# Attention steps, rope product and output projection of a transformer layer on eight cores: another order

### Which function is being tuned?

```python
xn = layernorm(x)                                   # x: 4 x 2048 x 2048
# attention, H = 16 heads, 128 plain + 64 rope columns each
nq  = rmsnorm(xn @ w_cq);   q_nope, q_rope = nq @ w_dq_nope, nq @ w_dq_rope
nkv = rmsnorm(xn @ w_ckv);  k_nope, v = nkv @ w_dk_nope, nkv @ w_dv
v = v / sqrt(H * 128);      k_rope = xn @ w_k_rope  # one for all heads
q, k = concat(q_nope, rope(q_rope)), concat(k_nope, rope(k_rope))
probs = softmax(causal(q @ k.T / sqrt(192)))
s = (probs @ v) @ w_proj                            # 2048 x 2048
# feed-forward, 2048 -> 8192 -> 2048, on the same xn
g = silu(gelu(clip(round((xn @ W1.T) / 0.1)) * 0.1) @ W2.T)
x = x + s * g
```

### What does the change do?

In attention, step 4, 5 and 6 compute one, one and two quarters of the next head's keys, and step 7 none; the value product of the first group of query tiles moves from step 6 to step 7. DVE computes the low part of step u-1 after the row maxima of step u. The second rope matmul uses all 128 rows. The stores of attention's results are issued in steps 1 and 4 of the next head.

The projection's first 16 weight pieces are loaded, cast and split in heads 14 and 15, and the results of heads 0 to 7 and 12 to 14 are loaded back in head 15. PE begins the projection with heads in the order PO: for query tiles 2 to 7 ahead of the last value products PV(15, 1, ·), then tiles 1 and 0, then head 15. From piece 18 on the subtraction is DVE's (`pr_low`), and POOL only issues the casts. The last column tile goes tile by tile. The rings of g, x and y tiles have 8 places, not 4.

```diff
+    PO = [0, 1, 2, 3, 4, 5, 6, 7, 12, 13, 14, 8, 9, 10, 11, 15]
...
-        WJ.append((w_pr_d[n // 16, n % 16], wf_b(len(WJ)), pr_w(n, 0), pr_w(n, 1)))
+        WJ.append((w_pr_d[n // 16, PO[n % 16]], wf_b(len(WJ)), pr_w(n, 0), pr_w(n, 1)))
 
     def wload(e, k):
 
-        if k >= 2:
+        if k >= J_PR + 20:
+            e.wait_ge(pr_lo, k - J_PR - 19)
+        elif k >= 2:
...
+
+    def pr_low(e, n):
+
+        k = J_PR + n
+        e.wait_ge(wf_ld[k % 2], 16 * (k // 2 + 1))
+        e.wait_ge(wh_ld[k % 4], 16 * (k // 4 + 1))
+        e.tensor_tensor(WJ[k][3], WJ[k][1], WJ[k][2], ALU.subtract).then_inc(pr_lo, 1)
...
-        if i >= 4 and h + 1 < H:
-            return [(True, h + 1, i - 4, 4 + 8 * h + i)]
+        if 4 <= i < 7 and h + 1 < H:
+            return [(True, h + 1, j, 8 + 8 * h + j) for j in ((0,), (1,), (2, 3))[i - 4]]
...
             return [(h - 1, 1, i - 2)]
-        if i == 6:
+        if i == 7:
             return [(h, 0, 0), (h, 0, 1)]
...
+        def o_load(h):
+            e.wait_ge(o_out[0], 32 * (h + 1))
+            e.wait_ge(o_out[1], 32 * (h + 1))
+            for lo in range(2):
+                e.dma_start(out=o_t(h, lo, 0, 1024), in_=o_d[lo, h]).then_inc(o_ld[h], 16)
...
                     wload(e, J_KV + 2 * h + 5)
+                if h >= 14:
+                    wload(e, J_PR + 8 * (h - 14) + i)
+                if h == 15 and i == 2:
+                    e.wait_ge(kv_mm, 4 + 8 * 15 + 4)
+                if h == 15 and i >= 2:
+                    for ho in ((0, 1), (2, 3), (4, 5), (6, 7), (12, 13), (14,))[i - 2]:
+                        o_load(ho)
...
-        for h in range(H):
-            if h == 0:
-                e.wait_ge(kv_mm, 4 + 8 * 15 + 4)
-                for n in range(15, 18):
-                    wload(e, J_PR + n)
-            e.wait_ge(o_out[0], 32 * (h + 1))
-            e.wait_ge(o_out[1], 32 * (h + 1))
-            if h < 15:
-                wload(e, J_PR + h)
-        e.wait_ge(s_mm, CH[-1])
+        e.wait_ge(pv_mm, 31)
+        for h in range(8, 12):
+            o_load(h)
+        for n in range(16, 18):
+            wload(e, J_PR + n)
+        e.wait_ge(pv_mm, 32)
+        o_load(15)
...
-        for o in range(4):
+        for o in range(8):
         for nt in range(4):
-            for n in range(26 + 16 * nt, min(64, 26 + 16 * (nt + 1))):
+            for n in range(26 if nt == 0 else 20 + 16 * nt, min(64, 36 + 16 * nt)):
                 wload(e, J_PR + n)
...
+        def piece(n):
+            if n == 10:
+                e.wait_ge(s_mm, CH[8 * 15])
+            if n == 14:
+                e.wait_ge(pv_mm, 30)
+            if n == 18:
+                e.wait_ge(s_mm, CH[-1])
+            if n == 22:
+                e.wait_ge(pv_mm, 32)
+            if n >= 26:
+                piece_done(e, n - 26)
+            if n >= 22:
+                e.wait_ge(pr_lo, n - 21)
+            wcast(e, J_PR + n)
...
                 e.tensor_scalar_mul(ph_t(u, 0, 0, n), p_t(u, 0, n), rc_t(u)).then_inc(p_hi, 1)
-                if i == 3 and h:
+                if i == 1 and h:
+                    o_store(h - 1, 0)
+                if i == 4 and h:
...
-                if i == 7:
-                    o_store(h, 0)
+                if h >= 14:
+                    n = 8 * (h - 14) + i
+                    piece(n)
+                    if n:
+                        wlow(e, J_PR + n - 1)
...
-        wlow(e, J_PR + 17)
-        for n in range(18, 26):
-            piece(n)
-            wlow(e, J_PR + n)
         for nt in range(4):
-            for n in range(26 + 16 * nt, min(64, 26 + 16 * (nt + 1))):
+            for n in range(18 if nt == 0 else 20 + 16 * nt, min(64, 36 + 16 * nt)):
                 piece(n)
-                wlow(e, J_PR + n)
             for tt in range(8):
                 o = 8 * nt + tt
                 e.wait_ge(ym_d, o + 1)
...
                 qh, ql = q_t(h, 0, 128 * i, 128), q_t(h, 1, 128 * i, 128)
                 e.matmul(o, qh, k_t(h, 0, k0, w), start=True, stop=False)
                 e.matmul(o, ql, k_t(h, 0, k0, w), start=False, stop=False)
                 e.matmul(o, qh, k_t(h, 1, k0, w), start=False, stop=False)
                 e.matmul(o, qr_t(h, 128 * i, 128), krr(0, k0, w), start=False, stop=False)
-                last = (k0 % 1024) + w == 128 * (i + 1)
-                i_ = e.matmul(o, qr_t(h, 128 * i, 128, r0, r0 + 64), krr(1, k0, w, r0, r0 + 64),
-                              start=False, stop=not last)
+                i_ = e.matmul(o, qr_t(h, 128 * i, 128), krr(1, k0, w), start=False, stop=not last)
                 if last:
                     m = 0 if k0 < 1024 else 1 + i % 2
...
+        def PJ(nt, kc, tt):
+            n, h = 16 * nt + kc, PO[kc]
+            o = banks[tt][:, 0:512]
+            oh, ol = o_t(h, 0, 128 * tt, 128), o_t(h, 1, 128 * tt, 128)
+            e.matmul(o, oh, pr_w(n, 0), start=(kc == 0), stop=False)
+            e.matmul(o, ol, pr_w(n, 0), start=False, stop=False)
+            i = e.matmul(o, oh, pr_w(n, 1), start=False, stop=(kc == 15))
+            if kc == 15:
+                i.then_inc(p_mm, 1)
+            return i
+
+        def p_wait(n):
+            if n < 18:
+                e.wait_ge(wsub, J_PR + n + 1)
+            else:
+                e.wait_ge(pr_lo, n - 17)
+
+        e.wait_ge(e_d, CH[-1])
+        e.wait_ge(kv_lo, 4 + 8 * 15 + 4)
+        for kc in range(15):
+            p_wait(kc)
+            e.wait_ge(o_ld[PO[kc]], 32)
+            for tt in range(2, 8):
+                PJ(0, kc, tt)
         PV(15, 1, 0)
         PV(15, 1, 1)
-
-        e.wait_ge(e_d, CH[-1])
-        e.wait_ge(kv_lo, 4 + 8 * 15 + 4)
+        for kc in range(15):
+            PJ(0, kc, 1)
         e.wait_ge(o_lo, 32)
-        for nt in range(4):
+        for kc in range(15):
+            PJ(0, kc, 0).then_inc(pr_kc, 1)
+        p_wait(15)
+        e.wait_ge(o_ld[15], 32)
+        for tt in range(8):
+            PJ(0, 15, tt)
+        for nt in range(1, 3):
             for kc in range(16):
-                n = 16 * nt + kc
-                e.wait_ge(wsub, J_PR + n + 1)
-                if nt == 0:
-                    e.wait_ge(o_ld[kc], 32)
+                p_wait(16 * nt + kc)
                 for tt in range(8):
-                    if nt and kc == 0:
+                    if kc == 0:
                         e.wait_ge(ym_d, 8 * (nt - 1) + tt + 1)
-                    o = banks[tt][:, 0:512]
-                    oh, ol = o_t(kc, 0, 128 * tt, 128), o_t(kc, 1, 128 * tt, 128)
-                    e.matmul(o, oh, pr_w(n, 0), start=(kc == 0), stop=False)
-                    e.matmul(o, ol, pr_w(n, 0), start=False, stop=False)
-                    i = e.matmul(o, oh, pr_w(n, 1), start=False, stop=(kc == 15))
-                    if kc == 15:
-                        i.then_inc(p_mm, 1)
+                    i = PJ(nt, kc, tt)
                 if kc < 15:
                     i.then_inc(pr_kc, 1)
+        for tt in range(8):
+            e.wait_ge(ym_d, 16 + tt + 1)
+            for kc in range(16):
+                if tt == 0:
+                    p_wait(48 + kc)
+                PJ(3, kc, tt)
 
 
     def vector_prog(e):
...
                 row_max(u)
+                if u:
+                    p_low(u - 1)
                 denom(u)
                 for item in kv_items(h, i):
                     kv_low(item)
                 for ph, g, half in pv_steps(h, i):
                     if half:
                         o_low(ph, g)
-                p_low(u)
+        p_low(127)
...
+        for nt in range(4):
+            for n in range(18 if nt == 0 else 20 + 16 * nt, min(64, 36 + 16 * nt)):
+                pr_low(e, n)
+            for tt in range(8):
+                o = 8 * nt + tt
+                e.wait_ge(p_mm, o + 1)
+                e.wait_ge(gx_ld[o % 8], 32 * (nt + 1))
+                if nt:
+                    e.wait_ge(y_out[o % 8], 16 * nt)
+                e.tensor_mul(y_t(o), banks[o % 8][:, 0:512], gt(o)).then_inc(ym_d, 1)
```

More of the change, by code:

```diff
@@ L136, in build_program @@
     PW = [17408 + 512 * i for i in range(6)] + [33280 + 512 * i for i in range(4)] + \
-        [25088 + 512 * i for i in range(8)] + [20480 + 512 * i for i in range(8)]
+        [25088 + 512 * i for i in range(4)] + [20480 + 512 * i for i in range(4)] + \
+        [27136 + 512 * i for i in range(4)] + [22528 + 512 * i for i in range(4)]
+    PO = [0, 1, 2, 3, 4, 5, 6, 7, 12, 13, 14, 8, 9, 10, 11, 15]
+    OT = [XN + 1024 * h for h in range(8)] + [Z + 1024 * h for h in range(4)] + \
+        [XN + 13312, XN + 10240, XN + 11264, Z + 8192]
     pr_w = lambda n, lo, c0=0, w=512: b(2 * (Z + PW[n % 26]) + 512 * lo + c0, w)
[L139 to L142, removed]
+    o_t = lambda h, lo, c0, n: b(2 * OT[h] + 1024 * lo + c0, n)
+    gt = lambda o: f(Z + 4096 + 512 * (o % 8), 512)
+    xr = lambda o: f(Z + 9216 + 512 * (o % 8), 512)
+    y_t = lambda o: f(Z + 13312 + 512 * (o % 8) if o % 8 < 6 else XN + 8192 + 512 * (o % 8 - 6), 512)
```

(56 more changed lines are left out.)

### Where does the old version spend its time?

The page is one execution under the profiler, slowest core; times in us unless marked ns, Lnnn a source line. Parts: engine busy times, 40 slices in busy tenths (PEclk is TensorE's granted clock), DMA queues, the critical chain, the costliest instruction groups (busy, mean ns, idle before and its releaser), DMA issues.

```text
span 4452.1 us, 57977 instructions; the slowest of 8 cores (4430.2 to 4452.1 us)
## 1 busy us (share of the span) xinstructions
PE 4010.3 (90%) x21972; PEld 2005.6 (45%) x21972; DVE 1343.6 (30%) x2375; ACT 674.1 (15%) x1494; POOL 1147.9 (26%) x944
## 2 busy tenths in 40 slices
PE   6899999999999999999999998888878788864687
PEld 5774444444444444444444444444434354421333
DVE  4431022223333333333333333444444444410000
ACT  3321111111000000000000013222222222200000
POOL 3013333321111111111111111444444444343321
PEclk9999999999999999999999999898989999987898
DMA  6213344442222222222222224454445444464432
GB/s 179 75 52 77 73 106 108 108 87 40 40 39 38 38 38 38 38 38 38 39 40 40 40 62 134 88 98 83 96 85 98 87 92 89 80 167 108 118 91 89
DMA packets 423808, 342.33 MB, mean 77 GB/s; under 512 B 325104, under 2 KB 343536, under 8 KB 421488
## 3 DMA queue, kind: packets, MB, share of 16 engines
q1 hardware_dynamic: 370768, 214.35, 20.0%
q0 software_dynamic: 52768, 124.29, 15.5%
HBM read 318.06 MB, written 42.99 MB: 81 GB/s over the span
## 4 chain that ended last, share of the span: by engine, by line
PE 77%; DMA 6%; POOL 4%; issue 4%; DVE 4%; ACT 3%; SPq 1%; DVEq 0%; POOLq 0%; ACTq 0%
PE pb L674 10%; PE pb L688 10%; PE pb L689 10%; PE pb L675 10%; PE pb L570 8%; PE pb L571 8%; PE pb L572 8%; DMA heap<-wpr 4%; POOL heap L512 4%; DVE heap L980 3%; ACT heap L1179 3%; PE pb L736 1%; PE pb L731 1%; PE pb L793 1%; PE pb L795 1%
## 5 line engine op out<-in xcount | busy, mean ns | idle before, releaser
L570 PE MATMUL pb<-heap 128*128 128x512 bf16 (+2 forms) x2880 | 833.3, 305 | 4.0 <-DVE heap L887 2.3
L571 PE MATMUL pb<-heap 128*128 128x512 bf16 (+2 forms) x2880 | 832.3, 305 | 0.0
L572 PE MATMUL pb<-heap 128*128 128x512 bf16 (+2 forms) x2880 | 831.0, 304 | 0.0
L674 PE MATMUL pb<-heap 128*128 128x512 bf16 x2048 | 776.2, 379 | 1.1 <-DVE heap L907 1.1
L688 PE MATMUL pb<-heap 128*128 128x512 bf16 x2048 | 776.2, 379 | 0.0
L689 PE MATMUL pb<-heap 128*128 128x512 bf16 x2048 | 776.2, 379 | 0.0
L675 PE MATMUL pb<-heap 128*128 128x512 bf16 x2048 | 776.2, 379 | 0.0
L512 POOL TENSOR_SCALAR heap<-heap 128x256 bf16<-128x256 f32 (+7 forms) x128 | 406.8, 3178 | 708.2 <-DVE heap L993 679.1
L951 DVE TENSOR_TENSOR heap<-heap,pb 128x512 f32<-128x512 f32 x480 | 324.0, 684 | 343.0 <-PE pb L689 342.8
L479 POOL TENSOR_TENSOR heap<-heap 128x512 bf16<-128x512 f32 x128 | 148.0, 1156 | 970.7 <-DVE heap L940 970.7
L219 POOL TENSOR_TENSOR heap<-heap 128x512 bf16<-128x512 f32 (+2 forms) x178 | 280.1, 1582 | 367.1 <-DMA heap<-wpr 196.1
(11 more groups left out here) (110 smaller groups left out, 3776.3 us busy)
## 6 DMA issues: line engine op xcount, KB each, us to landing
heap<-w POOLq DMA_DIRECT2D x128, 512.0 KB, 5.1
heap<-wdq SPq DMA_DIRECT2D x48, 384.0 KB, 3.8
heap<-xall SPq DMA_DIRECT2D x16, 1024.0 KB, 6.0
heap<-wpr SPq DMA_DIRECT2D x64, 256.0 KB, 2.9
heap<-wcq SPq DMA_DIRECT2D x24, 512.0 KB, 3.9
heap<-wdq POOLq DMA_DIRECT2D x48, 192.0 KB, 3.8
qD<-heap POOLq DMA_DIRECT2D x32, 256.0 KB, 4.5
heap<-qD SPq DMA_DIRECT2D x32, 256.0 KB, 3.2
```

The source lines that it names most:

```text
L570: e.matmul(o, wh, xh, start=first, stop=False)
L571: e.matmul(o, wh, xl, start=False, stop=False)
L572: return e.matmul(o, wl, xh, start=False, stop=last)
L674: e.matmul(o, w1_t(c, kc), xn(0, kc, 512 * hf, 512), start=(kc == 0), stop=False)
```

### What were the times without the change?

| | |
|---|---|
| time before, three runs | 4455.09, 4739.72, 4921.41 us (median 4739.72) |
| the profiled execution's own time | 4453.61 us |
| its span on the slowest core | 4452.1 us |
| spans of the eight cores | 4430.2 to 4452.1 us |
| mean granted PE clock | 0.951 to 0.953 |
| PE busy | 4010.3 us (90%) |
| DVE, ACT, POOL busy | 1343.6, 674.1, 1147.9 us |
| in attention, 3230 to 3330 us | PE busy 83.67 of 100 us, granted clock 0.90; DVE 44.24, ACT 25.76, POOL 45.19 |
| in the projection, 4080 to 4130 us | PE busy 0.00 of 50 us, POOL 17.91 |
| in the projection, 4300 to 4400 us | PE busy 93.63 of 100 us, granted clock 0.93 |

### What was expected?

PE, by what it waits for, was taken to set the time. Savings of 147, 60, 125, 26 and 30 us made 388 from 4452, or 4064; forecast 4090 us, 8 times in 10 within 4010 to 4370.

### What happened to the run time?

The edit saved 9.9% of the run time.

| | before | after |
|---|---|---|
| median of five runs, us | 4739.72 | 4076.56 |
| shortest run, us | 4454.57 | 4010.00 |
| profiled execution, us (its span) | 4453.61 (4452.1) | 4018.57 (4017.0) |
| mean granted PE clock, by core | 0.951 to 0.953 | 0.981 to 0.991 |
| PE busy | 90% | 96% |

The ratio is 0.9013, with a 95% interval of 0.8998 to 0.9028.

A forecast was written before the change was run, and what follows sets the result against it.

The forecast's parts named there:

- three things leave PE's path: Attention and projection: softmax waits, the 64-row matmul's extra distance and the tail's waits go; with the clock, 388 us from 4452.
- the margin of 26 us: Whole kernel: 4090 us forecast instead of the summed 4064, since a freed wait is partly taken up by the next.
- Softmax: Attention: earlier row maxima on DVE and earlier last keys remove 147 us of PE idle; 64 us stay.
- 26 were foreseen: Before the last value product: PE's 26 us wait there would be covered.
- The 64-row matmul: Attention score chunks: extra distance around 384 matmuls costs 65 to 77 us, of which 60 us were counted as saved.
- Denser work lifts the clock: PE's granted clock, 0.90 in attention: denser work should lift it a little, saving 30 us.
- The projection: Tail: pieces loaded ahead and split by DVE cut 491 us to 366, with 15 us waiting after the first column tile.
- The slower case: Attention steps 4 to 7: softmax cycle bounds, low part's new order adds 1.5 us to 128 steps; 4560 us, slower 0.03.

### Why was the prediction right, and what it mis-sized?

The main cause of the gain is the place of one DVE operation. Before, DVE computed the low part of a step's probabilities, for which it had to wait for POOL's high part, ahead of the next step's row maxima; the exponentials, and with them the score matmuls that reuse their banks, stood behind both. With that one order put back into the changed kernel it took 4341 us, not 4014, and attention was as long as in the kernel before (1198 against 1194 us). With that one order put into the kernel before, it took 4232 us, not about 4460: about half of the whole gain of some 440 us by itself. Attention then took 982 us.

- *The forecast that three things leave PE's path in attention and the projection, for 388 us and 4090 us with a margin*, held: the span fell by 435 us, the time from about 4455 to about 4014. That is at the fast edge of the range, 4010 to 4370; the margin of 26 us, for waits that take up part of what is freed, was not needed.
- *Softmax: 147 us of idle time go, 4 us a head stay.* The mechanism was right, and the size nearly: PE's idle time between the first and the last score chunk fell by 178 us, from 209 to 31 us in 16 heads, 2 us a head, and another 29 us went between that and the projection, where 26 were foreseen. The prediction counted the early row maxima and the early keys as one term. They are not equal: putting the keys back cost 40 us, putting the low part's order back 327.
- *The 64-row matmul: 60 us.* With the 64 rows put back the kernel took 53 us longer, and PE's busy time in attention was 72 us longer. But this gain exists only behind the other: with the low part in its old place, the 128-row matmul and the moved keys together left attention at 1198 us, against 1194 with neither. A term that shortens PE's work counts only where PE sets the pace; before the change, in the late steps of a head, the cycle through DVE, ACT and POOL did.
- *Denser work lifts the clock: 30 us.* The reason was right, the size less than half of what came. The granted clock in attention rose from 0.91 to 0.99. The matmuls of the kernel before kept PE busy for 985 us; with the 64 rows put back into the changed kernel, at a clock of 1.00, it was 912 us. So some 70 us are the clock's, 3 of the 73 being a value product that the window no longer holds. With the low part's order alone put back the clock was 0.90, and PE was busy for 939 us, not 840. The cause is visible in the kernel before. Its windows of 2.5 us behind one wait (length, PE busy and its count, granted clock, DMA share, GB/s):

```profile
3785.50:3788.00 2.50, 0.00 (x0) 0.89 0.78 150
3788.00:3790.50 2.50, 0.00 (x0) 0.50 0.00 0
3790.50:3793.00 2.50, 2.40 (x19) 0.50 0.03 7
3793.00:3795.50 2.50, 2.50 (x37) 0.74 0.00 0
3795.50:3798.00 2.50, 2.50 (x49) 1.00 0.65 114
```

  PE stood still, the clock fell from 2.4 to 1.2 GHz (0.50), and the first 2.5 us of work after the wait ran at half speed, the next in part. Such a wait costs more than its own length. The Trainium skill, page "TensorE: Matmul & The Clock Gate", section "HAM oscillation — how this bites in real kernels", describes this pattern for waits on transfers, where each wait makes the next piece of work start at the low clock; the trace agrees, here for waits on DVE. After the change the windows of 100 us from 2850 to 3550 us all show a clock of 1.00.
- *The projection: 125 us, with one wait of 15 us.* It gave 80 us, 485 to 405; with the 29 us ahead of it, 109 where 151 were foreseen. With the attention edits alone, and the projection as before, the kernel took about 4122 us, which leaves 108 us for the projection's new order. This is the term mis-sized most. The failed step is the count of what passes before the second column tile may begin: ten casts were foreseen, but 18 pieces and 16 loads of g and x stood in line behind the last value product, and PE waited 42.5 us. With the multiplications moved ahead of the last ten pieces the wait was 10.3 us and the kernel took 3980 to 3985 us. Another part is not the change's: on cores 2 and 3 of the profiled execution the granted clock was 0.81, neither of the two levels above, from about 3942 us to the end of their matmuls, although PE was busy for 9.9 of every 10 us; on the other six it was 0.97 or 0.98 over the last 97 us. On core 2, the slowest, that cost some 13 us (an estimate, 19% of the 68 us to its last matmul at 4010); its cause stays open.
- *The slower case, that the softmax cycle bounds steps 4 to 7 and the new order lengthens it*, was half right: the cycle did bound them, and the new order shortened it, from 13.0 us to 8.2 us between the row maxima of steps 6 and 7.

The errors partly cancelled, which is luck: the clock was put too low by some 40 us, the idle time by 31 and the matmul rows by 12, the projection too high by 45. Measured, the parts of the 435 us are 178 of idle time, 72 of matmul rows, 70 of clock, 29 before the projection and 80 in it; 6 are shifts at the windows' edges. The 128-row matmul and the moved keys were not run by themselves in the kernel before; that they bring nothing there is read from attention's length with the low part put back. Not run apart either were the stores' new place and the parts of the projection's change (the pieces loaded ahead, DVE's split, the new order).

### What carries over to other kernels?

DVE did its operations in the order of the program, so look in each step for an operation that waits on a slow partner and stands ahead of something that a third engine needs; moving it one step later can be worth more than removing work. Ask which cycle sets the pace before counting a saving on the busiest engine: here two of the edits left attention as long as it was until the third was made, and were worth 40 and 53 us after it. When long streams are reordered, count everything that passes between the last input and the first use, the neighbours' transfers too.

### What did the runs show of the hardware?

A matmul over 64 rows among matmuls over 128 costs time on both sides: 0.32 us from the one before and 0.32 us to the next, against 0.22 between equal ones, 53 us of kernel time over 384 of them. In the trace with the 64 rows put back, its weight load and that of the matmul behind it began only 0.01 us ahead of their matmuls, where a load between 128-row matmuls began a whole matmul (0.22 us) ahead; the extra 0.10 us a side is as long as a load (0.09 and 0.10 us). The Trainium skill, page "TensorEngine Tiling (Array Packing)", section "Key Properties", says that changing the tiling mode drains the engine; the delay would fit that, but no run here shows that a plain matmul of fewer rows is such a change. The other surprise was the size of the clock's share: half-speed stretches behind waits of up to 8.9 us cost some 70 us of PE's time in the kernel before, beside the 178 us of idle time that was taken away.
